# Gates, first units of the second convolution and weight layout in one block, exponentials in the attention's sums

## The chip, the cores and the metric

One core of one Trainium2 chip runs the whole kernel. The metric is the device time of one execution in microseconds, as the median of the runs of a kernel. Engines are named as in the profile: PE is TensorE, DVE VectorE, ACT ScalarE, POOL GpSimd, SP SyncE. Each has its own queue of instructions and runs it in order; between engines only semaphores order the work.

## The reference, cut to what matters

x and adj are 128 graphs of 128 nodes: x is (128, 128, 128) in float32, with 128 features a node, and adj has an adjacency matrix per graph. Four parts follow one another, each adding its result to x:

```
x = x + gnn0(layernorm(x), adj)        # normalized adjacency, one weight
x = x + experts(layernorm(x), edges)   # 4 experts, gates from a graph attention over 524288 edges
x = x + gnn1(layernorm(x), adj)        # (adj @ (x @ W)) + bias, PReLU
x = x + slices(layernorm(x))           # softmax over 64 slices per head, a bidirectional scan, projections
```

The gates of the second part come from the attention's sums: a layer norm over 16 numbers a node (4 heads of 4 experts), the mean over the heads, the best two of four experts, and a softmax over these two:

```
scores = layernorm(agg + b_gat).reshape(M, 4, 4).mean(1)
topk_s, topk_i = top_k(scores, 2);  w = softmax(topk_s)
out = sum over experts e of  gate_e * expert_e(x)
```

## The kernel before, in words

**Stages.** `program` calls the stages in order. Each stage is one or more blocks; a block gives every engine a queue of its own and ends with a barrier of all engines, so nothing of the next block starts before everything of this one is done.

1. `first_stage` computes gnn0, the outputs of all four experts for all nodes ("shares", written to HBM, 4 x 128 numbers a node), the turned adjacency (`adj_turned` in HBM), and sorts the edges. Its result `x1` goes to HBM.
2. `attention_stage` runs over the sorted edges and leaves the sums in `agg`, 128 partitions x (128 graphs x 16) float32, 8 KB a partition of SBUF. GpSimd gathers rows with indirect DMAs there.
3. `gate_stage` (block at line 1297) turns `agg` into `gates`. SP loads three rows (bias, gamma, beta of the layer norm). DVE does 33 operations in a chain, seven of them tiny memsets for two masks. ACT does two: the root of the variance (L1306) and the exponential (L1308). The part up to L1332 is the layer norm, from L1333 on are the scores, the comparisons of every expert with every other, and the softmax.
4. `clear_released` (L88 to L94) clears, in a block of its own on GpSimd, every semaphore that earlier stages gave back, one instruction each:

```
def clear_released(nc):
    with nc.Block() as block:
        @block.gpsimd
        def _(pool):
            for s in sorted(nc.released_uncleared_semaphores):
                pool.sem_clear(range(s, s + 1))
```

5. `lead_stage` (block at line 1406) does gnn1 for the first LEAD = 4 units of QUAD = 4 graphs, 16 of the 128 graphs. For a unit, SP loads its shares (1 MB), its part of x1 and of the turned adjacency (256 KB each). DVE mixes: x1 plus gate times share for four experts and four graphs, 16 operations (L1488, ACT having copied the unit's gates aside at L1458). Then come the statistics of the layer norm (L1500, L100 to L106, L1504), the root on ACT (L1463), the scaling (L1509, L1513), two times four matmuls (aggregate L1442, project L1449) with a copy by ACT between them (L1468), and four operations of bias, PReLU and residual (L1521 to L1530). GpSimd stores the unit to `x3` (L1427), and at the end waits until the stores have landed. The order on DVE is: mix and statistics of unit u, scaling of unit u - 1, addition of unit u - 3.
6. `clear_released` again.
7. `slice_stage` does the last part for all 32 units, and gnn1 for the 28 other units along with it. It has two blocks. The weights block (line 1634) brings the weights into the layout that the matmuls want: SP issues 28 loads (L1667), GpSimd makes two iotas (L1671, L1672) from which DVE makes small constant masks (L1713 to L1726); DVE waits for all loads and prepares the rows of two weights (L1730 to L1738); PE turns 70 blocks of weights of up to 128 x 128 by transposes (L1682) into PSUM, and ACT copies each out (L1701, L1704). Then ACT raises the decay rates (L1706), PE multiplies the slice weights with the rows (L1690, 16 matmuls), and DVE adds the bias and scales (L1742, L1744). The transposes go around the banks of PSUM, of which there are eight of 128 x 512 float32; here BANKS = 6:

```
for n, (source, _, _) in enumerate(turns):
    if n >= BANKS:
        pe.wait_ge(kept, n - BANKS + 1)
    rows = source.shape[0]
    nc.tensor.transpose(bank[n % BANKS][:, 0:rows], source, ident[0:rows, 0:rows]).then_inc(turned, 1)
```

The main block (line 1871) then loops over the 32 units. Its first operations on DVE are memsets (L2288 to L2290), and its first loads are a unit of x3, the shares and x1 of unit 4 and its adjacency. In it ACT writes `expo`, the exponentials of the slice softmax, 128 x 512 for each of four graphs of a unit (L2163), and DVE reads each twice, in a reduction (L2314) and in a multiplication (L2316).

**What sets the order around the change.** Nothing is planned or computed: each engine's order is the order of the statements in its function of the block. Semaphores carry counts, and waits are for constants here. `Chain` is a helper by which DVE waits for its own last instruction before a dependent one.

## Time and profile before

| what | value |
|---|---|
| median of 3 runs | 4820.93 us (4814.71 to 4831.23) |
| profiled execution, its own time | 4848.33 us |
| its span in the profile | 4846.6 us |
| DVE busy | 3946.7 us, 81% of the span |
| PE busy | 3235.3 us, 67% |
| ACT busy | 1742.1 us, 36% |
| POOL busy | 1512.1 us, 31% |
| gate block | 2721.1 to 2768.8 us |
| lead block | 2775.3 to 2838.5 us |
| weights block | 2846.5 to 2891.7 us |

The profile is one execution, with times from its start. In a row of the timeline stand start, duration (of a merged group from its first start to its last end), engine, line, operation, output and inputs, shapes and count, and in brackets how long the engine was idle ahead of it and what ended that. "SPq" and "POOLq" are the sequencers, which issue DMAs and handle semaphores. In a row of the windows view stand the stretch and its length, then busy time and count of PE, its weight loads, DVE, ACT and POOL, then the clock granted to TensorE as a share of 2.4 GHz (0.50 is 1.2 GHz), the mean busy share of the DMA engines and GB/s. In the source and tile views stand count, shortest, median and longest duration in ns, and the first and last start in us.

### The profile page before, as it was taken

The page shows a single profiled execution, that of the slowest core. Times are in us where ns is not written, and L with a number is a line of the kernel's source. Part 1 is how long each engine was busy: PE and PEld are TensorE (multiplying, and loading weights), DVE is VectorE, ACT ScalarE, POOL GpSimd, SP SyncE. Part 2 cuts the span into 40 slices and gives each one's busy share as a digit, 9 for nine tenths or more (in the row PEclk, how much of TensorE's full clock was granted, in tenths as well). Part 3 has the DMA queues.
Part 4 walks back from the last instruction along what each step waited for, and adds up shares of the span by engine and source line. Part 5 has one row for each costly group of instructions (what it writes and reads, how often), then busy time and mean ns, then how long its engine had stood idle before and what let it go on. Part 6 is the DMA issues. An engine that isn't in the chain of part 4 may idle for free. (4 is left out here: it accounts for less than half of the span.)

```text
span 4846.6 us, 75959 instructions
## 1 busy us (share of the span) xinstructions
PE 3235.3 (67%) x24126; PEld 2501.2 (52%) x24126; DVE 3946.7 (81%) x10001; ACT 1742.1 (36%) x3288; POOL 1512.1 (31%) x1494
## 2 busy tenths in 40 slices
PE   4898999982222222222222128999999999999999
PEld 3555655551222222222222126777787777777777
DVE  8999999996677777777777746888888888888875
ACT  3555555550111111111111113444454444444543
POOL 1321111100777777777777000111111111111111
PEclk8888888885555555555555557899999999999999
DMA  2221121211111111111111030111111111111100
GB/s 89 70 73 65 61 65 61 72 54 49 12 11 12 11 12 11 11 11 11 11 11 11 21 106 27 44 45 45 45 45 51 45 45 45 44 45 44 34 14 10
DMA packets 279301, 187.55 MB, mean 39 GB/s; under 512 B 85957, under 2 KB 238945, under 8 KB 278778
## 3 DMA queue, kind: packets, MB, share of 16 engines
q1 hardware_dynamic: 235770, 148.38, 10.4%
q0 software_dynamic: 43264, 35.74, 4.4%
q8 instruction: 152, 2.49, 0.2%
q14 instruction: 115, 0.94, 0.1%
HBM read 111.11 MB, written 72.89 MB: 38 GB/s over the span
## 5 line engine op out<-in xcount | busy, mean ns | idle before, releaser
L1050 POOL DMA_INDIRECT att_rows<-table,att_edges x1152 | 1090.0, 946 | 389.2 <-issue 353.8
L1086 PE MATMUL att_sums_ps<-att_msg_parts,att_hot 128*128 128x60 bf16 x1152 | 80.9, 234 | 859.7 <-DVE att_msg_parts L1236 859.7
L1086 PEld LDWEIGHTS att_sums_ps<-att_msg_parts,att_hot 128*128 128x128 bf16 x1152 | 61.6, 125 | 871.4 <-DVE att_msg_parts L1236 871.4
L379 POOL TENSOR_TENSOR one_xo<-one_act_out,one_xo 128x512 f32<-128x512 f32 x32 | 107.0, 3345 | 872.2 <-ACT one_act_out L530 872.2
L408 PEld LDWEIGHTS one_share_ps<-one_w,one_hid 128*128 128x128 f32 x2048 | 295.3, 229 | 115.6 <-issue 115.6
L1175 DVE TENSOR_TENSOR att_hot<-att_const_ps,att_near_f 128x2304 bf16<-128x2304 f32 x129 | 329.9, 2557 | 4.4
L1098 ACT COPY att_hotT<-att_hotT_ps 128x640 bf16<-128x640 bf16 (+1 forms) x258 | 152.3, 642 | 490.2 <-PE att_hotT_ps L1060 490.2
L408 PE MATMUL one_share_ps<-one_w,one_hid 128*128 128x128 f32 x2048 | 323.1, 321 | 0.0
L455 PE MATMUL one_hid_ps<-one_xnT,one_w 128*128 128x512 f32 x512 | 281.5, 688 | 18.3 <-ACT one_hid L547 18.3
L2041 PE MATMUL hy_bank<-hy_uT,hy_in_wT 128*128 128x256 f32 x1024 | 252.3, 404 | 0.0
L2113 PE MATMUL hy_bank<-hy_yg,hy_mix_w 128*128 128x256 f32 x1024 | 247.4, 398 | 1.1 <-DVE hy_yg L2488 1.1
L1928 POOL DMA_DIRECT2D x<-hy_g_xo x28 | 22.3, 797 | 697.9 <-DVE hy_g_xo L2523 697.9
L2033 PE MATMUL hy_bank<-hy_uT,hy_in_wT 128*128 128x256 f32 x1024 | 239.9, 396 | 0.0
L1915 POOL TENSOR_TENSOR hy_steps_of<-hy_either,hy_decay_of 128x512 f32<-128x512 f32 x128 | 129.3, 1037 | 317.7 <-DVE hy_decay_of L2420 317.7
L2113 PEld LDWEIGHTS hy_bank<-hy_yg,hy_mix_w 128*128 128x128 f32 x1024 | 196.6, 195 | 47.8 <-issue 16.1
L2041 PEld LDWEIGHTS hy_bank<-hy_uT,hy_in_wT 128*128 128x128 f32 x1024 | 202.6, 201 | 34.6
L2033 PEld LDWEIGHTS hy_bank<-hy_uT,hy_in_wT 128*128 128x128 f32 x1024 | 199.7, 195 | 35.6
L405 PE MATMUL one_share_ps<-one_b_row,one_ones_row 1*128 1x512 f32 x256 | 163.6, 723 | 57.8 <-ACT one_share L516 30.1
L1108 ACT ACTIVATE att_weight<-att_w_arg 128x36 f32<-128x36 f32 x128 | 29.8, 233 | 467.6 <-DVE att_w_arg L1215 467.6
L547 ACT ACTIVATE one_hid<-one_hid_ps,one_b 128x512 f32<-128x512 f32 x256 | 173.8, 695 | 66.7 <-PE one_hid_ps L455 66.3
L1080 PE MATMUL att_near_ps<-att_near_parts,att_hotT 128*128 128x16 bf16 x1152 | 52.1, 176 | 209.2 <-DVEq L1200 209.2
L1183 DVE TENSOR_TENSOR att_above<-att_rows,att_const_ps 128x576 bf16<-128x576 f32 x128 | 96.5, 754 | 99.8 <-issue 86.8
(475 smaller groups left out, 8883.6 us busy)
## 6 DMA issues: line engine op xcount, KB each, us to landing
shares<-one_share SPq DMA_DIRECT2D x32, 1024.0 KB, 4.2
hy_share<-shares SPq DMA_DIRECT2D x112, 256.0 KB, 2.7
att_rows<-table,att_edges POOLq DMA_INDIRECT x1152, 2.4
one_x<-in_x SPq DMA_DIRECT2D x32, 256.0 KB, 3.3
one_adj<-in_adj SPq DMA_DIRECT2D x32, 256.0 KB, 3.5
adj_turned<-one_adjT SPq DMA_DIRECT2D x32, 256.0 KB, 4.5
x<-one_xo SPq DMA_DIRECT2D x32, 256.0 KB, 2.4
hy_x<-x SPq DMA_DIRECT2D x32, 256.0 KB, 3.2
```

The lines of the kernel that those rows point to most:

```text
L405: nc.tensor.matmul(share_ps[:, j % 2].rearrange("p e f -> p (e f)"), ones_row[:, :], b2_row[:, :], start=True, stop=False, skip_group_chec ...
L408: last = nc.tensor.matmul(share_ps[:, j % 2, k // HID], hid[:, k, j * P:(j + 1) * P], w2_sb[:, k // HID, k % HID], start=False, stop=(k % ...
L455: nc.tensor.matmul(hid_ps[:, k % 2], w1_sb[:, k // HID, (k % HID) * P:(k % HID + 1) * P], xnT[:, :, :], start=True, stop=True).then_inc(hi ...
L547: nc.scalar.activation(hid[:, k], hid_ps[:, k % 2], ACT.Gelu, bias=b1_sb[:, k:k + 1]).then_inc(hid_ready, 1)
L1050: nc.gpsimd.indirect_dma_start(out=rows[:, u, t, :], out_offset=None, in_=table, in_offset=bass.IndirectOffsetOnAxis(ap=edges[:, u, 0, t, ...
L1086: last = nc.tensor.matmul(sums_of(u % 2), hot[:, u % 2, t], msg_parts[:, u % 2, t], start=(t == 0), stop=(t == TILES - 1))
L1098: nc.scalar.copy(hotT[:, slot, a:b], hotT_ps[:, k, 0:b - a]).then_inc(hotT_ready, 1)
L1175: tt(hot[:, slot], iota_c.unsqueeze(1).to_broadcast([P, 2 * TILES, P]), near_f[:, slot].rearrange("p k t -> p (k t)").unsqueeze(2).to_broa ...
L1915: last = nc.gpsimd.tensor_tensor(steps_of[:, 2 * pr + b], either[:, :].unsqueeze(1).to_broadcast([P, H, G]), decay_of[:, pr, b].unsqueeze( ...
L2033: last = mm(block_of(1, c), in_wT[:, k, D + c * P:D + (c + 1) * P], uT[:, k, :], start=(k == 0), stop=(k == C - 1))
L2041: last = mm(block_of(4, c), in_wT[:, k, c * P:(c + 1) * P], uT[:, k, :], start=(k == 0), stop=(k == C - 1))
L2113: last = mm(block_of(1, m), mix_w[:, k, m * P:(m + 1) * P], yg[:, k, :], start=(k == 0), stop=(k == C - 1))
```

## The change

`gate_stage` and `lead_stage` go, and so does one `clear_released`. Their work moves into the weights block of `slice_stage`, on the same engines, with the same operations on the same shapes:

- SP: the gates' three rows, then the 28 loads of weights, then shares, x1 and adjacency of the four units, unit after unit, with no wait (there is a buffer for each unit, as before). The lead stage's own loads of the weight, bias and slope of gnn1 go, since the weights block loads these already.
- GpSimd: the two iotas, then the store of each unit when it is done, and at the end a wait until the stores have landed.
- DVE, in this order: the constants from the iotas; masks and layer norm of the gates; the wait for all 28 loads and the preparation of the rows; scores, comparisons and softmax of the gates; mix and statistics of unit 0; bias and scale of the logit weights; then for u = 1 to 6 mix and statistics of u, scaling of u - 1, addition of u - 3, where there is such a unit.
- PE: the 70 transposes, now around three banks (0 to 2) instead of six; the 16 matmuls, now into bank 3; then aggregate and project of the four units in banks 4 to 7.
- ACT: the root for the gates; the 70 copies; the decay rates; the exponential of the gates; then the units' roots and copies. ACT no longer copies the gates aside; the mix reads `gates` itself.

The gates' larger temporaries lie in buffers of the units (`f_yT`, `f_act`, `f_sum`, `f_xo`) that are written only later. `agg` is allocated for the whole rest of the kernel, and the main block's `expo` is a view of it instead of a buffer of its own. `clear_released` stays once, behind the attention.

The diff, cut to its core (the bodies of the chains are those of the removed functions, with the new names):

```diff
...
-def gate_stage(nc, agg, b_gat, ln_gamma, ln_beta, gates):
...
-def lead_stage(nc, units, x_in, shares, gates, x_out, adj_turned, weight, bias, prelu_a):
...
-def slice_stage(nc, ident, x_in, x_out, t, x1, shares, gates, adj_turned):
+def slice_stage(nc, ident, x_in, x_out, t, x1, shares, gates, agg, adj_turned):
...
+            gate_rows = ws("gate_rows", [P, 3, HE])
...
+            f_x = ws("f_x", [P, LEAD, QUAD, P])
+            f_share = ws("f_share", [P, LEAD, QUAD, EXPERTS, P])
+            f_mixed = ws("f_mixed", [P, LEAD, QUAD, P])
...
+            f_yT_ps = [bank[4 + u % 2][:, :].rearrange("p (j f) -> p j f", j=QUAD) for u in range(LEAD)]
+            f_sum_ps = [bank[6 + u % 2][:, :].rearrange("p (j f) -> p j f", j=QUAD) for u in range(LEAD)]
...
-            BANKS = 6
+            BANKS = 3
 
             with nc.Block() as block:
                 @block.sync
                 def _(sp):
+                    for n, source in enumerate((t["L0_ffn_b_gat"], t["L0_ffn_ln_gamma"], t["L0_ffn_ln_beta"])):
+                        sp.dma_start(gate_rows[:, n], source.partition_broadcast(P)).then_inc(rows_loaded, 16)
...
+                    for u in range(LEAD):
+                        sp.dma_start(f_share[:, u].rearrange("p j e f -> p j (e f)"), f_share_rows[u]).then_inc(
+                            f_share_loaded[u], 16)
+                        sp.dma_start(f_x[:, u], f_x_rows[u]).then_inc(f_x_loaded[u], 16)
+                        sp.dma_start(f_adjT[:, u], f_turned_rows[u]).then_inc(f_adj_loaded[u], 16)
...
                     nc.gpsimd.iota(row_i[:, :], pattern=[[0, 1]], base=0, channel_multiplier=1).then_inc(pool_done, 1)
+                    for u in range(LEAD):
+                        pool.wait_ge(f_done, u + 1)
+                        pool.dma_start(f_xo_rows[u], f_xo[:, u]).then_inc(f_stored, 16)
+                    pool.wait_ge(f_stored, 16 * LEAD)
...
-                            last = nc.tensor.matmul(bank[6][:, h * G:(h + 1) * G], x_rows_w[at, h // 2, :],
+                            last = nc.tensor.matmul(bank[3][:, h * G:(h + 1) * G], x_rows_w[at, h // 2, :],
...
+                    for u in range(LEAD + 1):
+                        if u < LEAD:
+                            aggregate(u)
+                        if u:
+                            project(u - 1)
+
                 @block.scalar
                 def _(act):
+                    act.wait_ge(gate_asked, 1)
...
+                    nc.scalar.activation(gate_root[:, :], gate_var[:, :], ACT.Sqrt).then_inc(gate_rooted, 1)
                     for n, (source, to, scale) in enumerate(turns):
...
                     act.wait_ge(made, 3)
                     nc.scalar.activation(rate[:, :, :], log_rate[:, :, :], ACT.Exp).then_inc(kept, 1)
+                    act.wait_ge(gate_shifted, 1)
+                    nc.scalar.activation(gate_e[:, :, :], gap[:, :, :], ACT.Exp).then_inc(gate_raised, 1)
+                    for u in range(LEAD + 1):
+                        if u < LEAD:
+                            act.wait_ge(f_asked, u + 1)
+                            nc.scalar.activation(f_root[:, u], f_root_in[:, u], ACT.Sqrt).then_inc(f_rooted, 1)
+                        if u:
+                            act.wait_ge(f_yT_in_psum, u)
+                            nc.scalar.copy(f_yT[:, u - 1], f_yT_ps[u - 1]).then_inc(f_yT_ready, 1)
...
+                    linked(nc.vector.memset(masks[:, :, :, :], 0.0))
+                    for n in range(1, EXPERTS):
+                        nc.vector.memset(masks[:, 0, n, 0:n], 1.0)
+                        nc.vector.memset(masks[:, 1, n - 1, n:EXPERTS], 1.0)
+                    dve.wait_ge(rows_loaded, 48)
+                    linked(tt(row_a, agg[:, :, :], row_of(0), ALU.add))
+                    linked(reduce(gate_mean[:, :], row_a, AX_X, ALU.add))
...
+                    linked(reduce(gate_var[:, :], row_b, AX_X, ALU.add))
+                    ts(gate_var[:, :], gate_var[:, :], 1.0 / HE, LN_EPS, ALU.mult, ALU.add).then_inc(gate_asked, 1)
+                    dve.wait_ge(gate_rooted, 1)
+                    linked(nc.vector.reciprocal(gate_rstd[:, :], gate_root[:, :]))
+                    linked(tt(row_a, row_a, wide_rows(gate_rstd[:, :]), ALU.mult))
...
+                    linked(tt(row_a, row_a, row_of(2), ALU.add))
+
                     dve.wait_ge(loaded, 16 * 28)
                     for rows, cols in ((fx_rows, bfx_cols), (x_rows_w, bx_cols)):
...
+                    linked(reduce(scores[:, :, :], row_a.rearrange("p g (h e) -> p g e h", h=HEADS), AX_X, ALU.add))
+                    linked(ts(scores[:, :, :], scores[:, :, :], 1.0 / HEADS, None, ALU.mult))
...
+                    tt(gap[:, :, :], scores[:, :, :], best[:, :].unsqueeze(2).to_broadcast([P, graphs, EXPERTS]),
+                       ALU.subtract).then_inc(gate_shifted, 1)
+                    dve.wait_ge(gate_raised, 1)
+                    linked(tt(gate_e[:, :, :], gate_e[:, :, :], chosen[:, :, :], ALU.mult))
...
+                    linked(tt(gates[:, :, :], gate_e[:, :, :],
+                              gate_rstd[:, :].unsqueeze(2).to_broadcast([P, graphs, EXPERTS]), ALU.mult))
...
+                    def mix(u):
+                        mix_steps.unit(u)
+                        dve.wait_ge(f_x_loaded[u], 16)
+                        dve.wait_ge(f_share_loaded[u], 16)
+                        for e in range(EXPERTS):
+                            for j in range(QUAD):
+                                last = nc.vector.scalar_tensor_tensor(
+                                    out=f_mixed[:, u, j], in0=f_share[:, u, j, e],
+                                    scalar=gates[:, u * QUAD + j, e:e + 1],
+                                    in1=f_mixed[:, u, j] if e else f_x[:, u, j], op0=ALU.mult, op1=ALU.add)
+                            mix_steps.link(last)
...
+                    mix(0)
+                    statistics(0)
+
                     dve.wait_ge(folded, 2)
                     by_head = lambda ap: ap.rearrange("p (h g) -> p h g", h=H)
                     wide = cold[:, :].unsqueeze(2).to_broadcast([P, H, G])
-                    link(nc.vector.tensor_tensor(bias_sum[:, :, :], by_head(bank[6][:, :]),
+                    link(nc.vector.tensor_tensor(bias_sum[:, :, :], by_head(bank[3][:, :]),
                                                  slice_last[:, :].unsqueeze(1).to_broadcast([P, H, G]), ALU.add))
                     link(nc.vector.tensor_tensor(by_head(w_logit[:, :]), bias_sum[:, :, :], wide, ALU.mult))
+
+                    for u in range(1, LEAD + 3):
+                        if u < LEAD:
+                            mix(u)
+                            statistics(u)
+                        if u <= LEAD:
+                            scale_x(u - 1)
+                        if u >= 3:
+                            add(u - 3)
...
-        expo = sb("expo", [P, QUAD, H, G])
+        expo = agg[:, :, :].rearrange("p (j h a) e -> p j h (a e)", j=QUAD, h=H)
...
+            agg = gctx.enter_context(nc.sbuf_tensor("agg", [P, graphs, HE], F32))
...
-                agg = asb("agg", [P, graphs, HE])
...
-                gate_stage(nc, agg[:, :, :], t["L0_ffn_b_gat"], t["L0_ffn_ln_gamma"], t["L0_ffn_ln_beta"],
-                           gates[:, :, :])
             clear_released(nc)
-            lead_stage(nc, LEAD, x1, shares, gates, x3, adj_turned, t["L1_gnn_W"], t["L1_gnn_bias"], t["L1_gnn_prelu_a"])
-            clear_released(nc)
-            slice_stage(nc, ident, x3, out, t, x1, shares, gates, adj_turned)
+            slice_stage(nc, ident, x3, out, t, x1, shares, gates, agg, adj_turned)
...
```

## Rows read from the trace of the kernel before

**Rows 1.** Windows view of the serial stretch: busy us, instructions, clock, DMA share, GB/s.

```profile
2721.00:2769.00 48.00, 0.00 (x0) 0.00 (x0) 42.42 (x33) 3.50 (x4) 0.00 (x0) 0.50 0.00 1
...
2775.30:2834.60 59.30, 13.54 (x64) 12.31 (x64) 40.26 (x144) 4.96 (x13) 2.36 (x3) 0.54 0.38 122
2834.60:2846.50 11.90, 0.00 (x0) 0.00 (x0) 0.00 (x0) 0.00 (x0) 0.75 (x1) 0.50 0.07 22
2846.50:2891.40 44.90, 17.15 (x86) 13.89 (x86) 6.28 (x29) 14.83 (x72) 0.27 (x2) 0.58 0.37 102
```

**Rows 2.** Waits view, 2720 to 2905 us: total, times, longest.

```profile
DVE hyw_bias_sum L1742 <- PE hy_bank L1690: 17.4, 1, 17.4
DVE g_mixed L1488 <- DMA g_x<-x: 17.2, 1, 17.2
...
DVE g_mixed L1488 <- ACT g_gate L1458: 6.5, 3, 3.0
```

**Rows 3.** Timeline, end of attention and gate block: start us, duration us.

```profile
2718.34 2.29 DVE L1264 TENSOR_TENSOR agg<-att_state,att_denom 128x2048 f32<-128x2048 f32 x1
...
2724.82 2.29 DVE L1321 TENSOR_TENSOR gate_a<-agg,gate_rows 128x2048 f32<-128x2048 f32 x1 [3.36 <-DMA gate_rows<-in_L_ffn_ln_beta]
...
2745.27 3.78 DVE L1333 TENSOR_REDUCE gate_scores<-gate_a 128x512 f32<-128x2048 f32 x1
...
2765.02 0.63 ACT L1308 ACTIVATE gate_e<-gate_gap 128x512 f32<-128x512 f32 x1 [26.45 <-DVE gate_gap L1350]
...
2768.12 0.69 DVE L1356 TENSOR_TENSOR gates<-gate_e,gate_rstd 128x512 f32<-128x512 f32 x1
2775.38 0.33 SPq L1409 DMA_DIRECT2D g_w<-in_L_gnn_W  x1
```

**Rows 4.** Source view of line 94, the two clears.

```profile
L94 POOLq EVENT_SEMAPHORE_RANGE_CLEAR  x91: 37/38/47, 2769.3 to 2775.0; - x91
...
L94 POOLq EVENT_SEMAPHORE_RANGE_CLEAR  x117: 37/38/38, 2838.5 to 2845.9; - x117
```

**Rows 5.** Timeline of DVE, the lead block after its first unit.

```profile
2792.46 0.17 DVE L1504 TENSOR_SCALAR g_root_in<-g_var 128x4 f32<-128x4 f32 x1
...
2793.10 1.14 DVE L1488 SCALAR_TENSOR_TENSOR g_mixed<-g_share,g_gate,g_x 128x128 f32<-128x128 f32 x4 [0.47 <-ACT g_gate L1458]
...
2833.89 0.69 DVE L1530 TENSOR_TENSOR g_xo<-g_act_out,g_mixed 128x512 f32<-128x512 f32 x1
```

**Rows 6.** Timeline, the weights block and the first operation behind it.

```profile
2846.54 0.37 SPq L1667 DMA_DIRECT2D hyw_fx_rows<-in_L_ffn_W_fx  x1
...
2854.24 0.18 POOL L1671 IOTA hyw_iota_i<- 128x64 int32 x1 [18.61 <-issue]
...
2856.66 0.15 DVE L1726 TENSOR_SCALAR hyw_last_row<-hyw_row_f 128x1 f32<-128x1 f32 x1
...
2869.59 0.87 DVE L1730 TENSOR_SCALAR hyw_fx_rows<-hyw_fx_rows 128x127 f32<-128x127 f32 x4 [12.78 <-DMA hyw_log_rate<-in_L_ffn_hy_A_log]
...
2872.24 1.11 PE L1682 MATMUL hy_bank<-ident,hyw_fx_rows 128*128 128x128 f32 x4
...
2872.36 0.20 DVE L1738 RECIPROCAL hyw_cold<-hyw_temp 128x8 f32<-128x8 f32 x1
2872.75 0.91 ACT L1701 COPY hy_w_fxT<-hy_bank 128x128 f32<-128x128 f32 x4 [0.19 <-PE hy_bank L1682]
...
2885.82 1.28 ACT L1706 ACT_TABLE_LOAD   x1
...
2890.68 0.69 DVE L1744 TENSOR_TENSOR hy_w_logit<-hyw_bias_sum,hyw_cold 128x512 f32<-128x512 f32 x1
...
2891.94 0.06 DVE L2288 MEMSET hy_xn<- 128x4 f32 x1 [0.57 <-PEq L1634]
```

**Rows 7.** Source view of line 1671, GpSimd.

```profile
L1671 POOLq MODIFY_POOL_CONFIG  x2: 11/11/11, 2846.6 to 2846.7; - x2
```

**Rows 8.** Tile view of the exponentials: duration min/median/max in ns.

```profile
L2314 DVE TENSOR_REDUCE hy_mass<-hy_expo x128: 673/677/686, 2919.3 to 4777.0; 128x8 f32<-128x512 f32 x128
```

342 lines of the change are left out of this document (114 added, 228 removed).

## The prediction

> **What bounds the kernel now.** I read the slices of the page first. Around 2720 to 2890 us VectorE and TensorE both fall off, between the attention, which VectorE fills, and the slice stage, which TensorE fills. The windows view cuts that stretch into its blocks [rows 1]: each starts and ends with a barrier of all engines, so a microsecond saved in it is a microsecond of the kernel, and nothing of the stages on either side can cover it. VectorE is busy 42.4 us of the gate block's 48.0, 40.3 of the lead block's 59.3, and only 6.3 of the weights block's 44.9; in the 11.9 us between lead and weights it does nothing. The waits view says what VectorE waits for: in the lead block 17.2 us until its first loads land and 6.5 us for ScalarE's copies of the gates, in the weights block 17.4 us for TensorE [rows 2] and 12.8 us for the loads [rows 6]. The timeline gives the two ends: the attention's last operation ends at 2718.34 + 2.29 = 2720.6 us [rows 3], the slice stage's first VectorE operation starts at 2891.94 [rows 6]. So the stretch is 171.3 us, and the change rebuilds all of it and little else.
>
> **The new block, term by term, on VectorE's order.** S is its start. Ahead of it stays one clear of semaphores. In the trace that gap, from gates done (2768.81) to the next block's first load (2775.38), is 6.6 us, and 91 clears take 5.7 of it, 0.063 each [rows 3, 4]. The gate stage's six semaphores are no longer in that list: 6.2 us. S = 2720.6 + 6.2 = 2726.8.
>
> 1. Constants: from the weights block's first load (2846.54) to the end of the last small constant (2856.66 + 0.15) are 10.3 us, most of it the wait for GpSimd's iota, which starts 7.5 us after its configuration at 2846.7 [rows 6, 7]. I take 7.5 again, since the iota is once more the first operation behind a configuration and clears. Its bounds are nothing (as if configured already) and 11 us: of the 18.6 us that GpSimd was idle ahead of it, all but the clears' 7.4.
> 2. The gates' first half: seven tiny memsets for the masks (my estimate 0.3 us), then from the first addition to the reduction behind it, 2745.27 - 2724.82 = 20.4 us with ScalarE's root in it [rows 3]. The wait for the three rows (3.36 us there) costs nothing here: they are issued at S and land under the iota. Without that cover it would cost some 4 us. Sum: S + 31.0.
> 3. The weights: their wait opened 23.05 us after the first issue (2846.54 to 2869.59); with three more issues ahead of them, under 0.5 us each (0.33 and 0.37 in rows 3 and 6), it opens at S + 24.4, 6.6 us before VectorE comes. So the 12.8 us are gone. VectorE's work, 2869.59 to 2872.56, is 3.0 us: S + 34.0 [rows 6].
> 4. The gates' second half up to the exponential: 2765.02 - 2745.27 = 19.7 us [rows 3], S + 53.7. In this time TensorE and ScalarE turn the weights, 70 transposes. They took from 2872.24, less 0.5 us for the first two, to 2885.8: 14.0 us, 0.20 each, with six banks of PSUM. With three banks a transpose waits for the third copy before it. A round is 0.51 us from a transpose's start to its copy's start (2872.24 to 2872.75), some 0.27 for the copy (four in 0.91 overlap to 0.23), and my estimate of 0.07 for two signals: 0.85 us for three, 0.28 each, 19 us in all, 5 more than now. They start 2.2 us into step 3, at S + 33.2, and end at S + 52.5. Then ScalarE loads a table, 1.28 us, and raises the rates, 0.2: it is free for the gates at S + 54.0. **The two meet within 0.3 us**, and I count 0.3. At 0.20 a transpose there is no wait; if all three banks served like one and a half (0.35 each) it would be 5 us, and that is my upper end.
> 5. Exponential to gates: 2768.81 - 2765.02 = 3.8 us, S + 57.8 [rows 3].
> 6. First unit's mix and statistics: in the lead block they ran from the end of the 17.2 us wait, 2768.8 + 17.2 = 2786.0, to 2792.6: 6.6 us [rows 2, 5]. Its loads, issued behind the weights from about S + 20.5, need 10.7 us (2775.38 to 2786.0) and are there by about S + 32, half a block early [rows 2, 3]. S + 64.4. ScalarE's copies of the gates are dropped; the operations read the gates themselves.
> 7. Bias and logit weights: two operations of 0.69 us, 1.4; TensorE's products for them (about 4.1 us, from 2885.8 to the first of the two at 2889.95) are ready by S + 57: the 17.4 us are gone. S + 65.8 [rows 2, 6].
> 8. The other three units and all four ends: 2793.10 to 2834.58 is 41.5 us; less the other two waits on the copies, 3.0 each, 35.5 [rows 2, 5]. The order of mixes, scales and additions is that of the lead block, which had no other wait. S + 101.3.
> 9. GpSimd stores the last unit and waits. The old gap from the last addition (2834.58) to the next block (2846.54) is 12.0 us; 117 clears are 7.4 of it, and 0.6 are barrier. That leaves 4.0 for the store, and 0.57 us for the barrier [rows 1, 4 to 6]. S + 105.8, or 2832.6.
>
> Gain: 2891.9 - 2832.6 = **59 us**. As a check by what goes: the waits of 17.2, 6.5, 12.8 and 17.4 are 53.9; the gap behind the lead block shrinks from 12.0 to 4.0, 8.0 more; the clear's 6.2 now stand where 4.2 us led to the gates' first addition (2720.6 to 2724.8), 2.0 less; masks and meeting take 0.6: 59.3. What is added, three banks' slower turns, lies beside the gates' second half. SP issues the same loads, fewer by three (the lead's own weights are now the slice stage's); GpSimd's four stores and two iotas are the same. New waits hold up nothing else: behind ScalarE's for the gates stand only the four units' roots and copies, asked for from S + 64 on; behind TensorE's for the scaled inputs only those units' products; behind GpSimd's only their stores; SP waits for nothing. VectorE's wait for the exponential holds up all, which is why step 4 decides.
>
> The exponentials in the attention's sums change no instruction. VectorE's reduction over 128x512 of them takes 677 ns [rows 8], and a multiplication of the same size follows it. The same memory is read once now: the addition on agg takes 2.29 us, as the write to it does [rows 3], for four times the elements and 3.4 times the time, so nothing marks it as slow. I count zero, with bounds of 0.1 us each way per unit, or 3 us.
>
> The profiled execution is 4848.3 us around a span of 4846.6, 27 above the median of 4820.9. By the sum it becomes 4789, and the median **4761**.
>
> Two rules of the Trainium skill speak on terms of this sum. "ScalarE: Activation LUTs", What ACT_TABLE_LOAD costs, gives 1.28 us for a load and 1.38 for a drain. By that, ScalarE would reach the gates 1.4 us later and the gain would be 1.4 less; here the first exponential behind the turns starts about 1.3 us after the load does, so I keep the row. "GPSIMD Engine Reference", Instruction dispatch, gives about 6 us for the first call to newly loaded code. By that, the iota would come 1.5 us sooner than the 7.5 of the row; I keep the row here too.
>
> **The rivals.** *ScalarE becomes the bound.* The meeting in step 4 has no slack. If the turns go at 0.35 us, or a gap between blocks of transposes drops the clock (0.58 as the mean of that block), all behind it moves by 5 us, 4766. For it: the clock was 0.50 in most of this stretch [rows 1]. Against: six banks were never short.
> *The iota starts at once.* The gates then start when their rows land, at about S + 4; weights come at S + 24.4, VectorE would be there at about S + 24.5, and the turns move with it: 6.5 us more, 4755. Against: the wait stands in rows 6 and 7 behind the same kind of configuration.
> *Nothing is gained:* that the stretch was hidden. It would be 4821. The barriers exclude it, as long as the slice stage runs on at its pace; a change of its pace by 2.3% (45 of 1955 us) from new addresses in SBUF would be needed to eat 45 us, and no row shows one.
> *Slower: the exponentials' new place.* Each unit reads it eight times on VectorE, 256 times in all. If those reads took twice as long, as when two engines want one memory, that is 0.68 us each, 175 us: 4761 + 175 = 4936. It turns the sign from 59 / 256 = 0.23 us each on. For it: the place is shared with a stage before. Against: that stage is over, and reads from it ran at the usual rate [rows 3].
>
> **How the numbers follow.** Forecast 0.74, ScalarE as bound 0.12, iota at once 0.06, nothing gained 0.05, exponentials slow 0.03. The runs before spread over 16 us, so a median moves by some 6. About 0.3%, 14 us, is the least that can be told from no change. Forecast and first two rivals span 4755 to 4766; bounds of the terms add 6 on each side, the medians 6 more: 4743 to 4780. The exponentials' case, 4936, and that of no gain, 4821, are left out of it; with the chance of a step missed altogether that makes 2 in 10. Faster, the first three cases: 0.92; same 0.05; slower 0.03.
>
> **What would show it.** Attention's end to the slice stage's first operation: 112 us in place of 171. Step by step: one clear of about 85; no wait of VectorE for weights, for the lead loads or for TensorE's products; an iota wait near 7.5; a wait of under 1 us for the gates' exponential; 70 turns in 17 to 20 us. From there on 32 units at the pace of before. The forecast is wrong if VectorE waits over 5 us for ScalarE or for the iota beyond 7.5, or if the slice stage's length changes by over 10 us.

## The result and the profile after

| what | before | after |
|---|---|---|
| median of the runs | 4823.11 us (4814.71 to 4831.23, 4 runs) | 4760.93 us (4755.68 to 4768.48, 4 runs) |
| ratio | | 0.9873, 95% interval 0.9860 to 0.9886 |
| profiled execution, its own time | 4848.33 us | 4762.73 us |
| its span | 4846.6 us | 4761.0 us |
| attention's end to the slice stage's first operation | 171.3 us | 111.2 us |
| from there to the end of the span | 1954.7 us | 1928.1 us |

The kernel is 62 us faster by the medians. The two profiled executions differ by 85.6 us, though, and only 60.1 of them lie in the rebuilt stretch. The other 25 or so lie outside it, in the stages that the change does not rebuild; where they come from is the first question of the experiments.

The stretch of after, from VectorE's timeline. Step numbers below are those of the prediction, S is the block's start.

```profile
2719.42 2.29 DVE L1264 TENSOR_TENSOR agg<-att_state,att_denom 128x2048 f32<-128x2048 f32 x1
2728.03 0.17 DVE L1541 MEMSET hy_ones<- 128x128 f32 x1 [6.32 <-PEq L90]
2735.97 0.20 DVE L1543 CAST hyw_iota_f<-hyw_iota_i 128x64 f32<-128x64 int32 x1 [7.78 <-POOL hyw_row_i L1462]
...
2738.09 0.15 DVE L1554 TENSOR_SCALAR hyw_last_row<-hyw_row_f 128x1 f32<-128x1 f32 x1
...
2738.49 2.29 DVE L1568 TENSOR_TENSOR hyw_f_yT<-agg,hyw_gate_rows 128x2048 f32<-128x2048 f32 x1
...
2756.60 2.29 DVE L1579 TENSOR_TENSOR hyw_f_yT<-hyw_f_yT,hyw_gate_rows 128x2048 f32<-128x2048 f32 x1
2758.92 0.87 DVE L1584 TENSOR_SCALAR hyw_fx_rows<-hyw_fx_rows 128x127 f32<-128x127 f32 x4
...
2761.70 0.20 DVE L1592 RECIPROCAL hyw_cold<-hyw_temp 128x8 f32<-128x8 f32 x1
...
2780.99 0.69 DVE L1610 TENSOR_TENSOR hyw_gap<-hyw_scores,hyw_best 128x512 f32<-128x512 f32 x1
2782.37 0.69 DVE L1613 TENSOR_TENSOR hyw_gate_e<-hyw_gate_e,hyw_chosen 128x512 f32<-128x512 f32 x1 [0.70 <-ACT hyw_gate_e L1527]
...
2784.81 0.69 DVE L1616 TENSOR_TENSOR gates<-hyw_gate_e,hyw_gate_rstd 128x512 f32<-128x512 f32 x1
2785.53 1.14 DVE L1630 SCALAR_TENSOR_TENSOR hyw_f_mixed<-hyw_f_share,gates,hyw_f_x 128x128 f32<-128x128 f32 x4
...
2792.03 0.68 DVE L1673 TENSOR_TENSOR hyw_bias_sum<-hy_bank,hyw_slice_last 128x512 f32<-128x512 f32 x1
2792.75 0.69 DVE L1675 TENSOR_TENSOR hy_w_logit<-hyw_bias_sum,hyw_cold 128x512 f32<-128x512 f32 x1
...
2828.06 0.69 DVE L1665 TENSOR_TENSOR hyw_f_xo<-hyw_f_act,hyw_f_mixed 128x512 f32<-128x512 f32 x1
2832.94 0.06 DVE L2228 MEMSET hy_xn<- 128x4 f32 x1 [4.19 <-PEq L1417]
```

Read the brackets first. Four waits of over half a microsecond are left: 6.32 us for the barrier and the one clear, 7.78 for GpSimd's iotas, 0.70 for ScalarE's exponential, and 4.19 at the end for the last store. A row without a bracket found everything ready. So the first row of the weights (2758.92) did not wait for its 28 loads, the first mix (2785.53) not for its shares, and the bias (2792.03) not for TensorE. These three were 12.8, 17.2 and 17.4 us in [rows 2, 6]. The waits for copies of the gates (6.5 us in [rows 2]) are gone with the copies. The 17.2 us were not all loads: they run from gates done (2768.81) to the first mix (2786.04) and hold the 6.6 us of the first clear and its barriers; the loads were the 10.7 from 2775.38 on.

The one clear that is left, in the source view of line 94; [rows 4] had two, of 91 and 117:

```profile
L94 POOLq EVENT_SEMAPHORE_RANGE_CLEAR  x85: 37/38/47, 2722.2 to 2727.6; - x85
```

ScalarE's timeline over the place where the prediction let it meet VectorE:

```profile
2763.14 9.34 ACT L1520 COPY hy_in_wT<-hy_bank 128x128 f32<-128x128 f32 x40
...
2773.45 5.04 ACT L1523 ACTIVATE hy_mix_w<-hy_bank,hyw_norm_cols 128x128 f32<-128x128 f32 x16 [0.41 <-PE hy_bank L1476]
...
2779.55 1.28 ACT L1525 ACT_TABLE_LOAD   x1
2780.84 0.22 ACT L1525 ACTIVATE hy_rate<-hyw_log_rate 128x16 f32<-128x16 f32 x1
2781.71 0.63 ACT L1527 ACTIVATE hyw_gate_e<-hyw_gap 128x512 f32<-128x512 f32 x1 [0.65 <-DVE hyw_gap L1610]
```

ScalarE was free at 2781.06 and waited 0.65 us for VectorE, whose `gap` was ready at 2781.68. VectorE's own 0.70 us behind that is the exponential itself. The windows view of the clear and of the new block (columns as in [rows 1]):

```profile
2721.80:2727.80 6.00, 0.00 (x0) 0.00 (x0) 0.00 (x0) 0.00 (x0) 0.00 (x0) 0.50 0.00 0
2727.90:2832.30 104.40, 34.55 (x150) 26.09 (x150) 88.72 (x206) 24.08 (x84) 3.47 (x6) 0.57 0.38 115
```

VectorE is busy 88.7 of 104.4 us, where in the three blocks before it was busy 89.0 of 152.2 [rows 1]. VectorE's own work takes as long as before; what went is idle time, and not all of it by being filled. From the rows of before, gaps that other work now covers are the loads of the first unit (10.7), of the weights (12.8) and of the gates' rows (3.4), and TensorE's products (17.4): 44 of the 60.1 us. The copies of the gates that are left out are 6.5, and some 9 are a clear and the barriers of blocks that are gone. The exponentials at their new place, in the tile view, show the duration that [rows 8] had:

```profile
L2254 DVE TENSOR_REDUCE hy_mass<-agg x128: 673/677/680, 2860.0 to 4694.0; 128x8 f32<-128x512 f32 x128
```

### The profile page after: what moved, and what is told of

Read it like the earlier page. It is cut to its first block and busy times, and to the rows that moved or that the text cites. A ratio compares the mean times of both kernels' runs of the same rounds, so it can differ in the third digit from the quotient of the medians.

```text
span 4761.0 us, 75788 instructions
## 1 busy us (share of the span) xinstructions
PE 3109.9 (65%) x24126; PEld 2446.2 (51%) x24126; DVE 3950.0 (83%) x10001; ACT 1737.9 (37%) x3282; POOL 1508.7 (32%) x1494
## 5 line engine op out<-in xcount | busy, mean ns | idle before, releaser
L408 PEld LDWEIGHTS one_share_ps<-one_w,one_hid 128*128 128x128 f32 x2048 | 280.7, 220 | 106.2 <-issue 106.2
L408 PE MATMUL one_share_ps<-one_w,one_hid 128*128 128x128 f32 x2048 | 308.4, 312 | 0.0
L455 PE MATMUL one_hid_ps<-one_xnT,one_w 128*128 128x512 f32 x512 | 257.0, 625 | 29.8 <-ACT one_hid L547 29.8
L1981 PE MATMUL hy_bank<-hy_uT,hy_in_wT 128*128 128x256 f32 x1024 | 236.2, 385 | 0.0
L2053 PE MATMUL hy_bank<-hy_yg,hy_mix_w 128*128 128x256 f32 x1024 | 234.2, 382 | 1.1 <-DVE hy_yg L2428 1.1
L1973 PE MATMUL hy_bank<-hy_uT,hy_in_wT 128*128 128x256 f32 x1024 | 227.1, 380 | 0.0
L1973 PEld LDWEIGHTS hy_bank<-hy_uT,hy_in_wT 128*128 128x128 f32 x1024 | 195.4, 191 | 26.9
L1981 PEld LDWEIGHTS hy_bank<-hy_uT,hy_in_wT 128*128 128x128 f32 x1024 | 195.7, 194 | 26.0
```

Source lines behind the costliest of these rows:

```text
L408: last = nc.tensor.matmul(share_ps[:, j % 2, k // HID], hid[:, k, j * P:(j + 1) * P], w2_sb[:, k // HID, k % HID], start=False, stop=(k % ...
L455: nc.tensor.matmul(hid_ps[:, k % 2], w1_sb[:, k // HID, (k % HID) * P:(k % HID + 1) * P], xnT[:, :, :], start=True, stop=True).then_inc(hi ...
L1973: last = mm(block_of(1, c), in_wT[:, k, D + c * P:D + (c + 1) * P], uT[:, k, :], start=(k == 0), stop=(k == C - 1))
L1981: last = mm(block_of(4, c), in_wT[:, k, c * P:(c + 1) * P], uT[:, k, :], start=(k == 0), stop=(k == C - 1))
L2053: last = mm(block_of(1, m), mix_w[:, k, m * P:(m + 1) * P], yg[:, k, :], start=(k == 0), stop=(k == C - 1))
```

## The experiments

The theory: each wait went because work of another stage now stands in it, and each block's end that went took its clears and its barrier along; the stages on both sides are untouched. Rivals: that part of the gain comes from the exponentials' new place or from a change of pace in the slice stage; that a term which the prediction hid under a cover was in truth nothing, so that the cover did nothing; and that ScalarE had room that three banks used up. Each was tried by an edit of its own. Two covers were not taken away by an edit, that of the weights' loads and that of TensorE's products; for them the rows before and after speak, and for the loads also the two kernels with early rows and clears, in which VectorE comes to them early. "Stretch" is again attention's end to the slice stage's first operation in VectorE's timeline. Runs of one chip are compared with the kernel before on that chip.

| kernel | median, us | before on that chip | ratio, 95% interval | stretch, us |
|---|---|---|---|---|
| before again | 4824.02 | 4821.90 | 0.9996 (0.9986 to 1.0007) | 170.2 |
| exponentials moved, nothing else | 4820.39 | 4821.90 | 0.9996 (0.9983 to 1.0010) | 170.4 |
| lead loads late | 4762.23 | 4821.90 | 0.9858 (0.9838 to 0.9878) | 114.8 |
| constants late | 4758.11 | 4821.90 | 0.9851 (0.9832 to 0.9870) | 107.3 |
| two banks | 4765.97 | 4828.18 | 0.9871 (0.9854 to 0.9887) | 120.6 |
| six banks | 4760.54 | 4828.18 | 0.9858 (0.9838 to 0.9877) | 111.1 |
| gates copied aside | 4769.71 | 4828.18 | 0.9877 (0.9853 to 0.9900) | 117.8 |
| two clears | 4765.43 | 4828.18 | 0.9868 (0.9848 to 0.9888) | 117.0 |
| after again | 4760.98 | 4821.66 | 0.9874 (0.9858 to 0.9891) | 111.2 |
| early rows and clears | 4759.47 | 4821.66 | 0.9877 (0.9857 to 0.9897) | 105.9 |
| lead loads late, small ones ahead | 4767.47 | 4821.66 | 0.9886 (0.9866 to 0.9906) | 119.4 |
| early rows, clears split | 4754.41 | 4823.78 | 0.9856 (0.9840 to 0.9872) | 101.9 |

The medians are those of 2 to 10 runs. The interval of a changed kernel is 0.3 to 0.5% wide, 15 to 23 us, so the medians alone do not settle an edit worth 3 to 10 us. Nor is a ratio the quotient of the two medians beside it: with late loads it is 0.9858, where the medians give 0.9876. The stretch does settle it, since a barrier stands at its end and the profile shows every wait in it. It is read from one profiled execution of each kernel: after and its repeat both gave 111.2, before and its repeat 171.3 and 170.2. The slice stage behind it took 1920.7 to 1935.5 us in the profiles of the changed kernels, a spread wider than what any edit here is worth.

### Before again, and the exponentials alone

The first is the kernel before with no edit, the second this:

```diff
...
-        expo = sb("expo", [P, QUAD, H, G])
+        expo = agg[:, :, :].rearrange("p (j h a) e -> p j h (a e)", j=QUAD, h=H)
...
+            agg = gctx.enter_context(nc.sbuf_tensor("agg", [P, graphs, HE], F32))
...
```

> The kernel before once more, unchanged. The two profiled executions differ by more than the change accounts for: the slice stage took 1954.7 us before and 1928.1 after, with a granted clock of 0.85 and 0.9 in its slices. Theory V (the gain is VectorE's chain in the stretch between attention and slice stage, some 60 us, and nothing else): the ratio to the kernel before is 1.00 within its interval, and a second profile of the unchanged kernel can show a slice stage of 1928 as well, with the clock at 0.9; the stretch is 171.3 us again within 1. Rival C (the change itself brings a higher clock or a faster slice stage): the unchanged kernel shows 0.85 and about 1955 us again.

> The kernel before with one part of the change alone: the sums live on and the exponentials are a view of them. Theory V: no change, the ratio within 0.3% of 1, reads of the exponentials at 677 and 691 ns, stretch 171.3 us. Rival E (the place matters for the slice stage's pace, as gain or loss): those reads take another time, or the slice stage changes by more than 10 us at an equal clock.

The repeat of before had a span of 4817.6 us, 29 shorter than the first profile of before, and took 1927.5 us from the slice stage's first operation to the end, in place of 1954.7; after took 1928.1 and 1923.7. The windows view of the long slice part, first in the profile of before that the prediction used, then in its repeat:

```profile
2900.00:4840.00 1940.00, 1849.38 (x13887) 1509.08 (x13888) 1618.82 (x4346) 922.86 (x1510) 240.36 (x251) 0.92 0.13 40
```

```profile
2900.00:4810.00 1910.00, 1777.83 (x13879) 1477.33 (x13880) 1615.94 (x4345) 919.75 (x1510) 240.31 (x251) 0.98 0.13 40
```

VectorE, ScalarE and GpSimd have the same busy time; TensorE has 72 us more in the first, at a granted clock of 0.92 against 0.98. So the 25 us outside the stretch are no part of the change: the unchanged kernel loses them too, and they go with the clock of one execution. That makes 60.1 the change's own gain in the profiles, 59.0 against the repeat's stretch (most of the 1.1 between the two is VectorE's wait for TensorE's products, 17.4 and 16.5 us), beside 62 in the medians. The exponentials alone changed neither the time (0.9996) nor the slice part (1924.0 us): that rival is out, and no cost of the move shows. What it can be good for is memory, 8 KB a partition, now that `agg` is kept to the end; a kernel without it was not tried.

### Lead loads late, and with the small ones ahead

In after the first unit's loads are issued at 2748.44 us and used at 2785.53, 37 us later. Here SyncE issues them only when the gates' exponential is done:

```diff
+                    sp.wait_ge(gate_raised, 1)
                     for u in range(LEAD):
                         sp.dma_start(f_share[:, u].rearrange("p j e f -> p j (e f)"), f_share_rows[u]).then_inc(
```

> The changed kernel, with SP holding back the loads of the four units until the gates' exponential is done, so that their cover is gone. Theory V: the loads are issued at about S + 54.5, where S is the block's start, and the first unit needs 10.7 us from there, as in the lead block of before: S + 65, while VectorE wants it at S + 57.6. VectorE waits 7 to 8 us, and the stretch grows from 111.2 to about 119, total about 0.2% over the changed kernel. Rival L (the loads never bound the lead block, its wait of 17.2 us was the barrier and the clear): no wait above 2 us.

The wait came back, at half the size that was expected: the loads took 6.8 us from their first issue (2780.86) to the mix (2787.69), not the 10.7 that the prediction had from the lead block. In the timeline of this kernel:

```profile
2780.86 0.38 SPq L1455 DMA_DIRECT2D hyw_f_share<-shares  x1
...
2781.28 0.51 SPq L1457 DMA_DIRECT2D hyw_f_x<-x  x1
...
2787.69 1.14 DVE L1631 SCALAR_TENSOR_TENSOR hyw_f_mixed<-hyw_f_share,gates,hyw_f_x 128x128 f32<-128x128 f32 x4 [3.70 <-DMA hyw_f_x<-x]
```

The lead block had issued three more loads ahead of the unit's: a weight of 128 x 128 and, broadcast to all partitions, the bias and the slope. The next kernel puts these three back in the same place:

```diff
...
+                    sp.wait_ge(gate_raised, 1)
+                    sp.dma_start(f_w[:, :], t["L1_gnn_W"]).then_inc(f_small_loaded, 16)
+                    sp.dma_start(f_bias[:, :], t["L1_gnn_bias"].partition_broadcast(P)).then_inc(f_small_loaded, 16)
+                    sp.dma_start(f_slope[:, :], t["L1_gnn_prelu_a"].partition_broadcast(P)).then_inc(f_small_loaded, 16)
...
```

> The run with the late loads of the four units once more, now with the lead block's own three small loads (a weight, and a bias and a slope broadcast to all partitions) ahead of them in the queue, as they stood before the change. In the lead block the first unit had landed 10.7 us after the first issue; in the run with late loads 6.8 us after it. Theory Q (the small broadcast loads ahead make the difference, of which their issue is only 1.4 us): 10 to 11 us from first issue to VectorE's first mix, its wait 7 us in place of 3.7. Rival (the difference comes from the block's start, where the engines fetch instructions): 8 us and a wait of 5.

The timeline of this kernel:

```profile
2780.42 0.33 SPq L1456 DMA_DIRECT2D hyw_f_w<-in_L_gnn_W  x1
...
2781.74 0.44 SPq L1460 DMA_DIRECT2D hyw_f_share<-shares  x1
...
2790.93 1.14 DVE L1637 SCALAR_TENSOR_TENSOR hyw_f_mixed<-hyw_f_share,gates,hyw_f_x 128x128 f32<-128x128 f32 x4 [7.38 <-DMA hyw_f_x<-x]
```

Now 10.5 us from the first issue to the mix, as in the lead block. Of the 3.7 us more, 1.3 are SyncE issuing the three (2780.42 to 2781.74); from the issue of the shares on it still takes 9.2 us against 6.8. So three small loads slow a megabyte behind them by 2.4 us besides their own issue. What in them does it, the broadcast or the small pieces, was not taken apart. The stretch is 4.6 us longer than with late loads alone, and not 3.7: 0.6 of it is the clear, whose 85 instructions took 44 ns each in this kernel and 38 in the other (a gap of 6.88 us ahead of the block for 6.32). The change dropped these loads from the lead's part, so 3.7 of the 17.2 us did not need the merge to go.

### Constants late

The constants, and with them the wait for the iotas, go behind the gates' first half:

```diff
-                    dve.wait_ge(pool_done, 2)
-                    nc.vector.tensor_copy(iota_f[:, :], iota_i[:, :])
...
                     tt, ts = nc.vector.tensor_tensor, nc.vector.tensor_scalar
...
+                    dve.wait_ge(pool_done, 2)
+                    nc.vector.tensor_copy(iota_f[:, :], iota_i[:, :])
...
                     dve.wait_ge(loaded, 16 * 28)
```

> The changed kernel with the constants that need the iota behind the gates' first half. Theory V: the iota's wait of 7.8 us is hidden; VectorE waits instead for the gates' three rows until about S + 3.7, so preparation of the weights' rows starts at about S + 27 in place of S + 31.0, after the weights' loads (S + 24 at the latest), and all behind it moves with it: stretch 107 us, 4 less than 111.2; total 4 us less than the changed kernel. Rival (another engine's time comes up once the iota is hidden, the weights' loads or ScalarE's copies): VectorE waits for one of these and the stretch stays within 1.5 us of 111.

The stretch fell by 3.9 us to 107.3. The iota's 7.8 is gone, and the gates' rows, which in after land under it, now end last, in the waits view:

```profile
DVE hyw_f_yT L1555 <- DMA hyw_gate_rows<-in_L_ffn_ln_beta: 3.9, 1, 3.9
```

7.8 less 3.9 is the 3.9 that was gained. This also shows that the cover of step 2 is real, at the price given there (some 4 us).

### Two banks, six banks

```diff
-            BANKS = 3
+            BANKS = 2
```

The kernel with six has `BANKS = 6`, and the slice products go to bank 6 instead of bank 3.

> The changed kernel with the 70 transposes around two banks of PSUM in place of three. The round from a transpose to the end of its copy was estimated at 0.85 us, and the three banks gave 0.26 a transpose, so the round is 0.79. Theory S (the meeting of ScalarE and VectorE at the gates' exponential has no slack, so ScalarE's turns set the end as soon as they are slower): 0.40 a transpose, 28 us for 70, ScalarE free at S + 62.7 in place of 53.1, VectorE waits 9 us, stretch 120. Rival (there is slack, or another copy rate than the round): stretch under 114.

> The changed kernel with the transposes around six banks, as before the change. Theory V: the turns take 14 us in place of 18.5, ScalarE is free for the gates 4.5 us sooner, and nothing comes of it, since VectorE arrives at S + 53.8 either way: stretch 111.2 within 0.7. Rival S' (ScalarE's lateness already costs something in the changed kernel): the stretch gets 1 us shorter or more.

With two banks ScalarE is the bound. The waits view, and TensorE's transposes in the source view (duration as shortest, median, longest), of the kernel with two:

```profile
DVE hyw_gate_e L1613 <- ACT hyw_gate_e L1527: 10.3, 1, 10.3
```

```profile
L1476 PE MATMUL hy_bank<-ident,hyw_in_rows x36: 473/476/478, 2757.7 to 2772.2; 128*128 128x128 f32 x36
```

The windows view of the 70 turns, from the first transpose to the table load behind the last copy: two banks, three (after), six.

```profile
2755.50:2784.20 28.70, 27.11 (x70) 12.73 (x70) 20.10 (x15) 19.15 (x70) 0.00 (x0) 0.50 0.40 124
```

```profile
2761.00:2779.50 18.50, 17.80 (x70) 10.94 (x70) 18.07 (x12) 15.88 (x70) 0.00 (x0) 0.68 0.61 189
```

```profile
2761.00:2775.30 14.30, 13.34 (x70) 10.43 (x70) 13.92 (x10) 13.45 (x71) 0.00 (x0) 0.86 0.78 243
```

A turn costs 0.41, 0.26 and 0.20 us, and the granted clock is 0.50, 0.68 and 0.86. Two banks cost 9.4 us of stretch, and six gain nothing (111.1), since ScalarE only waits longer for VectorE, 4.93 us in place of 0.65. So step 4's reading holds from both sides: at three banks the turns are hidden, and only just.

### Gates copied aside again

```diff
...
+                            nc.scalar.copy(f_gate[:, u], gates[:, u * QUAD:(u + 1) * QUAD, :]).then_inc(f_gate_kept, 1)
...
+                        dve.wait_ge(f_gate_kept, u + 1)
...
-                                    scalar=gates[:, u * QUAD + j, e:e + 1],
+                                    scalar=f_gate[:, u, j, e:e + 1],
```

> The changed kernel with ScalarE copying each unit's gates aside again, in the place in its order that it had before. Theory V: the waits of 0.5, 3.0 and 3.0 us come back, since the copies for units 2 and 3 stand behind the copies of the products of units 0 and 1, and some 0.4 for unit 0: stretch 111.2 + 6.5 to 7 = 118. Rival (the waits on the copies were a matter of the old order alone and something else would fill the time): under 2 us more.

In the waits view of this kernel the three waits of [rows 2] are back almost to the digit, and the stretch is 6.5 us longer:

```profile
DVE hyw_f_mixed L1636 <- ACT hyw_f_gate L1533: 6.4, 3, 3.0
```

The gates' copy for unit 2 stands behind ScalarE's copy of unit 0's sums out of PSUM, and so comes when TensorE is done with that unit and not when the gates are there; the same for unit 3 behind unit 1.

### Two clears

```diff
             clear_released(nc)
+            clear_released(nc)
             slice_stage(nc, ident, x3, out, t, x1, shares, gates, agg, adj_turned)
```

> The changed kernel with the clear of 85 semaphores doubled, a block with nothing in it but GpSimd's clears. Theory V: 85 x 0.063 = 5.4 us and some 0.8 for the barriers, 6.2 us more: stretch 117.4. Rival (part of a clear's block is hidden, or instructions ahead of the big block load under it): 3 us or less.

VectorE's gap ahead of the block grew from 6.32 to 12.33 us for 85 clears more and one barrier more, in its timeline:

```profile
2732.14 0.17 DVE L1541 MEMSET hy_ones<- 128x128 f32 x1 [12.33 <-PEq L90]
```

The clears ran from 2720.3 to 2731.7, 170 in 11.4 us with the barrier between the two blocks; the 85 of after ran from 2722.2 to 2727.6, 5.4 us or 0.064 each. So a clear of this length costs 6.0 us, 5.4 of it the instructions and some 0.6 the barriers.

### The two versions that were to be faster, and after again

The first of them has the constants late, loads the gates' three rows inside the attention's block, and clears there, behind the library call on GpSimd that the attention needs anyway, what the first stage gave back:

```diff
...
                 nc.gpsimd.partition_all_reduce(top[:, :], top_part[:, :], P, RMAX).then_inc(top_done, 1)
+                for s in sorted(nc.released_uncleared_semaphores):
+                    pool.sem_clear(range(s, s + 1))
...
```

> The changed kernel once more, unchanged, to stand beside the next run on the same chip. Theory V: stretch 111.2 us within 0.5, about 60 us less than the kernel before in the medians as in the stretch, ratio 0.987 to 0.988.

> The changed kernel with three waits of VectorE's chain taken out: the constants that need the iota stand behind the gates' first half (as in the run with late constants, 4 us), the gates' three rows are loaded at the attention's start (the wait of 3.9 us that came up there goes), and the semaphores of the stages ahead of the attention are cleared by GpSimd inside the attention's block, where it waits some 12 us for its first gather anyway, so that the clear behind the attention has only the attention's own. Theory V: with 25 to 30 clears left the gap behind the attention is 2.5 to 3 us in place of 6.3; the preparation of the weights starts at about S + 23.5, just after their loads; stretch 107.3 - 3.9 - 3.5 = 100, and the total 11 us less than the changed kernel. Rival W (the weights' loads come up as the wait once the rest is gone): VectorE waits for them 1 us or more. Rival A (the clears in the attention's block delay its gathers): the attention ends later by the time of the clears.

105.9 us and not 100. The wait for the rows was gone, but two things stood in its place. The source view of line 94 still has all 85 clears, as a semaphore cleared in another block stays on the list, and they took 44 ns each here and not 38, so the gap ahead of the block was 7.20 us. And VectorE now comes to the weights 23.1 us after their first issue (2729.70), where they land at 25.1, so it waits, as Rival W had it and its timeline shows:

```profile
L94 POOLq EVENT_SEMAPHORE_RANGE_CLEAR  x85: 44/44/44, 2723.1 to 2729.3; - x85
```

```profile
2754.75 0.87 DVE L1586 TENSOR_SCALAR hyw_fx_rows<-hyw_fx_rows 128x127 f32<-128x127 f32 x4 [1.94 <-DMA hyw_log_rate<-in_L_ffn_hy_A_log]
```

Rival A has at most 0.6 us, and they lie ahead of the stretch: with the 54 clears and the three loads in the attention's block, its first gather comes 19.2 us behind VectorE's first operation there (1192.44 to 1211.68), and 18.6 in after again (1192.91 to 1211.51). The attention's end comes 1530.2 us behind that operation, and 1530.1 in after again.

The last kernel mends the first of the two: the 54 that are cleared early are left out behind.

```diff
-            for s in sorted(nc.released_uncleared_semaphores):
+            for s in sorted(set(nc.released_uncleared_semaphores) - CLEARED):
                 pool.sem_clear(range(s, s + 1))
...
+                    CLEARED.add(s)
```

> The variant with the constants late, the gates' rows loaded in the attention and the early clears, and now the 54 semaphores that are cleared inside the attention are left out of the clear behind it, which had all 85 of them. Theory T: each clear costs its 0.063 to 0.073 us on the path between the attention's end and the block, and 31 of them cost 2.0 to 2.3 us in place of 6.2. The gap of 7.2 us shrinks to 3.2, and so does everything behind it, since the block itself is not changed: a stretch of 101.9 us (105.9 less 4.0), VectorE's wait for the weights again near 1.9 us, and a time some 9 us under the changed kernel's, 4752, with a ratio to the kernel before of 0.9855. Theory V: the gap is the barriers' and not the clears', or SyncE's loads are what sets the block's start, and the gap stays over 6 us: a stretch of 105 to 106 us and 4757. Theory W: the weights' loads, which start 4 us earlier too but compete with nothing new, take longer, and the wait for them grows by what the gap loses: again 105 to 106 us, with a wait of 5 to 6 us.

The source view of the clear in this kernel, and VectorE's timeline at the block's start and at the weights:

```profile
L97 POOLq EVENT_SEMAPHORE_RANGE_CLEAR  x31: 44/44/44, 2718.4 to 2720.5; - x31
```

```profile
2720.97 0.17 DVE L1547 MEMSET hy_ones<- 128x128 f32 x1 [3.04 <-PEq L93]
...
2745.78 0.87 DVE L1590 TENSOR_SCALAR hyw_fx_rows<-hyw_fx_rows 128x127 f32<-128x127 f32 x4 [1.81 <-DMA hyw_log_rate<-in_L_ffn_hy_A_log]
```

The gap is 3.04 us with 31 clears in it, the wait for the weights stayed at 1.8, and the stretch is 101.9, as Theory T had it: the clears are the gap, and V and W fall. The time, 4754.41, is 6.6 us under that of after again, 8.7 with each measured against before on its own chip (69.4 and 60.7), where 9.3 us of stretch went. The four runs of each do not overlap (4753.35 to 4757.02, and 4759.64 to 4763.31), though they are from two chips, and the two intervals against before overlap. So its median is the lowest of those measured here and its stretch the shortest, and its lead over after is shown by the stretch rather than by the intervals. Against the kernel with only the constants late (0.9851, four runs from 4753.54 to 4762.43) the times tell nothing apart; there too only the stretch does, 101.9 for 107.3. The attention ahead of it took 1530.8 us in the last kernel, counted as above, 0.7 more than in after again, so a part of the gain may be given back there.

## Why the prediction came out

Predicted were 4761.0 us, 4743 to 4780; measured, 4760.93. That they agree to 0.1 us is luck: the sum gives 59.3 us off a median of 4820.93, which is 4761.6; the median of before then came out at 4823.11 with one run more, and the gain in the medians at 62.2. What the sum can be held to is the stretch, where it gave 59.3 and the profiles 60.1 or 59.0. The cause was the predicted one, idle time between barriers that other work covers, copies left out and a clear fewer. Most terms were off by parts of a microsecond, and two prices that lay under a cover, where they do not touch the sum, by 2 and 4. In offsets from S:

| step | predicted | measured |
|---|---|---|
| attention's end to S | 6.2 | 6.2 |
| 1, constants | 10.3 | 10.3 |
| 2, gates' first half | 31.0 | 31.0 |
| 3, weights' rows | 34.0 | 34.0 |
| 4, gap ready | 53.7 | 53.8 |
| 4, ScalarE free | 54.0 | 53.1 |
| 5, gates | 57.8 | 57.6 |
| 6, first mix and statistics | 64.4 | 64.2 |
| 7, logit weights | 65.8 | 65.5 |
| 8, last addition | 101.3 | 100.8 |
| 9, slice stage | 105.8 | 105.0 |

*Steps 1 to 3, 5 to 7* held to 0.3 us, as work moved with its durations. The landing of the weights, S + 24.4 in step 3, could be seen only where VectorE comes early: 25.1 us behind their first issue. In after this issue comes 1.3 us behind S, so by estimate they land at S + 26.4, and the cover was 4.6 us and not 6.6. With the constants late VectorE came at S + 27.1 and found them there. The rival that let the iota start at once would so have gained 4.6 us and not 6.5. The first unit's loads were issued at S + 20.5, as said. In step 1 the wait for the iotas was 7.8 us again; in the other kernels where VectorE meets it, it was 7.7 to 7.8, and 8.7 with the exponentials alone. The Trainium skill's "GPSIMD Engine Reference", Instruction dispatch, gives about 6 us for the first call to newly loaded code; here the row decides, 7.7 before and 7.8 after.

*Step 4* missed in its parts. The 70 turns took 18.5 us where 19 were written, though 70 at a third of 0.85 us are 19.8: by its own round the prediction would have had ScalarE late by 0.8 us and not 0.3. Nor was there a steady round. In the timeline the first 40 copies take 9.34 us, 0.23 each, and the 16 of `hy_mix_w` 5.04, 0.31 each, a round for three of 0.70 us and then of 0.94. TensorE's transposes for the two groups, in the source view, and ScalarE's copies of them, in the tile views:

```profile
L1476 PE MATMUL hy_bank<-ident,hyw_in_rows x36: 314/328/477, 2762.7 to 2771.3; 128*128 128x128 f32 x36
L1476 PE MATMUL hy_bank<-ident,hyw_mix_rows x16: 421/475/477, 2772.9 to 2777.6; 128*128 128x128 f32 x16
```

```profile
L1520 ACT COPY hy_in_wT<-hy_bank x40: 173/266/271, 2763.1 to 2772.3; 128x128 f32<-128x128 f32 x36, 128x16 f32<-128x16 f32 x4
L1523 ACT ACTIVATE hy_mix_w<-hy_bank,hyw_norm_cols x16: 361/368/369, 2773.5 to 2778.1; 128x128 f32<-128x128 f32 x16
```

Two things differ between the groups. The transposes take 328 ns in the median and then 475, the duration that all have at two banks; the granted clock is 0.82, a mean of both levels, from 2762.7 to 2771.6 and 0.50 from 2773.0 to 2778.1. And the copies of `hy_mix_w` multiply by a column and take 368 ns for 266. The two differences, 0.147 and 0.102 us, add up to 0.25, and the round grew by 0.24, so by this sum both take part. With six banks, where both groups have transposes of 328 ns in the median, the second group's turns are the slower ones as well, 0.27 us for 0.17, so the clock alone does not make the difference. The prediction held both fixed, at 0.27 for a copy and at the transposes that it saw first; its round was too long for the one group and too short for the other, and the mean came out near because the errors met. So the rival of ScalarE as the bound was nearer than its 0.12 made it look: had the 36 transposes also taken 475 ns, the turns would by this sum have taken some 1.8 us more (36 times a third of 0.147), and ScalarE, with 0.65 to spare, would have come about a microsecond late.

The table load took 1.28 us and the next activation began 0.01 behind it. The drain of 1.38 us that the Trainium skill's "ScalarE: Activation LUTs", What ACT_TABLE_LOAD costs, adds to a load does not show in these rows, and neither does a gain smaller by the 1.4 us.

*Step 6's cover* was right in that nothing waited, and wrong in its price: the 10.7 us for the first unit's loads are 6.8 when they are not issued behind three small ones. Late loads cost 3.6 us of stretch (114.8 against 111.2), where the expectation said 7 to 8.

*Step 8* was 0.2 us shorter than predicted (35.3 for 35.5), *step 9* 0.3 (4.2 for 4.5). The sum of the small misses, 0.8 us, is the gain of 60.1 in place of 59.3; against the repeat of before, with its stretch of 170.2, it is 59.0.

*The rivals* fell one by one: ScalarE did not become the bound with three banks (it did with two), the iota did not start at once, the gain was not hidden, and *the exponentials* changed nothing, alone (0.9996) or with the rest (677 ns before and after). *The base* was sound: the prediction subtracted from a profiled execution 27 us above the median and carried that offset over. By it the profiled execution of after would be 4789; it was 4762.7, as the offset, which went with the lower clock of that one execution, did not come again. Against the median that cancels, and only a comparison of the two profiles as they stand would have called it 86 us of gain.

## What to carry to other kernels

Between two barriers, look at each engine's idle time by its cause; work of the neighbouring block that is independent of that cause fits in it, and the gain is the wait up to the length of what was moved in. After that the next wait is close: here one cover had 0.65 us to spare, and two edits that took another's cover away ran into waits of 3.9 and 1.9 us. A block's end is priced here by what it clears, 0.06 to 0.07 us for each semaphore, and a change of some 1% is measured within a stretch bounded by barriers, not by the spans of two profiles.

## What the runs showed that was not expected

- Clearing semaphores one by one is 0.06 to 0.07 us each on GpSimd's queue, with every engine standing: 31 took 2.2 us, 85 took 5.4 to 6.3. The same instruction was 38 ns in most kernels and 44 in three, the two that cleared inside the attention and the one with the three small loads, which did not; what makes the difference is open.
- Three small loads ahead of a unit's first load delayed its landing by 3.7 us, 1.3 of them their issue.
- The clock granted during the 70 turns went with the number of PSUM banks, 0.50, 0.68 and 0.86 for two, three and six (at two it was the lower level, 1.2 GHz, throughout), and the same transposes took 475 or 328 ns. Whether the gaps between transposes bring the clock down, or the lower clock makes the gaps, these runs do not tell apart.
- One execution of the same kernel had 72 us more TensorE time in the slice stage at a granted clock of 0.92 than another at 0.98, and was 27 us longer there.
